# Every third tile of the output pass gets its scaled h added by VectorE instead of by a TensorE identity product

## The diff under test

A tile whose number is 2 modulo 3 (26 of the 79) gets no identity product of h. TensorE closes its bank after the shift row; VectorE adds the bank to the scaled h in `arena`, and the statistics and ScalarE's last pass then read `arena` instead of the bank. In VectorE's program the new addition for tile j + 2 stands ahead of the statistics of tile j + 1 and waits for the bank of tile j + 2. The diff, whole but for the list of semaphores:

```diff
+    semaphore "summed"
...
@@ -249,6 +249,10 @@
         def steady(i, n, least):
 
             return not isinstance(i, int) or n >= least
+
+        def by_vector(j):
+
+            return j % 3 == 2
 
         def zcols(n):
             return zres[:, n * D:(n + 1) * D] if isinstance(n, int) else zres[:, bass.ds(n * D, D)]
@@ -675,10 +679,12 @@
                         pe.wait_ge(S["o_ready"], n - X + 1)
                     if steady(i, n, 4):
                         take_x1(i, j)
-                    pe.matmul(p_out[slot][0:rows, :], ones3[:, 0:rows], shift3, start=False, stop=False)
-                    pe.wait_ge(S["scaled"], n + 1)
-                    pe.matmul(p_out[slot][0:rows, :], ident[0:rows, 0:rows], zcols(n)[0:rows], start=False,
-                              stop=True).then_inc(S["res_ready"], 1)
+                    last = pe.matmul(p_out[slot][0:rows, :], ones3[:, 0:rows], shift3, start=False, stop=by_vector(j))
+                    if not by_vector(j):
+                        pe.wait_ge(S["scaled"], n + 1)
+                        last = pe.matmul(p_out[slot][0:rows, :], ident[0:rows, 0:rows], zcols(n)[0:rows], start=False,
+                                         stop=True)
+                    last.then_inc(S["res_ready"], 1)
 
             node_steps(pe, residual, 0, 0)
 
@@ -829,7 +835,8 @@
                     act.wait_ge(S["nmr_ready"], NT + n + 1)
                     if steady(i, n, X):
                         act.wait_ge(out_stored[slot], 16 * use)
-                    act.activation(out_rows[slot][0:rows], p_out[slot][0:rows, :], ACT.Identity, scale=col(rstd, slot)[0:rows],
+                    rows_in = zcols(n) if by_vector(j) else p_out[slot]
+                    act.activation(out_rows[slot][0:rows], rows_in[0:rows, :], ACT.Identity, scale=col(rstd, slot)[0:rows],
                                    bias=col(nmr, slot)[0:rows]).then_inc(S["o_ready"], 1)
 
             node_steps(act, out_acts, 1, 0)
@@ -1088,6 +1095,9 @@
 
 
             def out_vec(i, j):
+                if by_vector(j + 1) and exists(i, j + 1):
+                    n, slot, use, rows = tile(i, j + 1)
+                    dve.wait_ge(S["summed"], 2 * use + slot // 3 + 1)
                 if exists(i, j + 3):
                     n, slot, use, rows = tile(i, j + 3)
                     if not steady(i, n, X):
@@ -1097,10 +1107,19 @@
                     else:
                         dve.wait_ge(h_patched[slot], 16 * use)
                     dve.tensor_tensor(zcols(n)[0:rows], zcols(n)[0:rows], p_misc[0:rows, :], ALU.mult).then_inc(S["scaled"], 1)
+                if by_vector(j + 2) and exists(i, j + 2):
+                    n, slot, use, rows = tile(i, j + 2)
+                    dve.wait_ge(S["scaled"], n + 1)
+                    dve.wait_ge(S["res_ready"], n + 1)
+                    dve.tensor_tensor(zcols(n)[0:rows], zcols(n)[0:rows], p_out[slot][0:rows, :], ALU.add
+                                      ).then_inc(S["summed"], 1)
                 if exists(i, j + 1):
                     n, slot, use, rows = tile(i, j + 1)
-                    dve.wait_ge(S["res_ready"], n + 1)
-                    row_stats(slot, rows, p_out[slot][0:rows, :])
+                    if by_vector(j + 1):
+                        row_stats(slot, rows, zcols(n)[0:rows])
+                    else:
+                        dve.wait_ge(S["res_ready"], n + 1)
+                        row_stats(slot, rows, p_out[slot][0:rows, :])
                 if exists(i, j):
                     n, slot, use, rows = tile(i, j)
                     reciprocal(n, slot, rows, NT)
```

More of the change, by code:

```diff
@@ L213, in build @@
             "carry0", "rank_step", "row_numbers", "rows_ready", "cols_psum", "same16_step", "same16_ready",
-            "acc_zeroed", "negb_ready", "rows_v", "table_sent", "reloaded", "table_float", "away_ready", "table_clear",
+            "acc_zeroed", "negb_ready", "rows_v", "table_sent", "reloaded", "table_float", "away_ready", "table_clear", "summed",
         )}
```

## What the kernel has to compute

```python
def _layernorm(x, axis=-1, eps=1e-05):
    m = jnp.mean(x, axis=axis, keepdims=True)
    v = jnp.var(x, axis=axis, keepdims=True)
    return (x - m) / jnp.sqrt(v + eps)

# first network: 5,000 edges, 64 paths over 16 segments of 32 columns
contrib = path_coeffs[None, :, None] * x1[:, i1, :] * x2[:, i2, :]      # x1 = x[src], x2 = edge_attr
edge_out = zeros.at[:, i3, :].add(contrib)
x = _layernorm(x + zeros(10000, 512).at[dst].add(edge_out))

# second network
agg = segment_sum(x[src], dst);  indeg = segment_sum(1, dst)
h = where(indeg > 0, agg, x)
h = relu(h @ W.T + b)
h = (h - mean(h, 0)) * rsqrt(var(h, 0) + 1e-05) * gamma + beta          # over the 10,000 nodes
out = _layernorm(x + h)                                                 # x: (10000, 512) float32
```

## The kernel as it stood

| | |
|---|---|
| runs of the kernel before | 944.1, 944.5, 948.89 us; median 944.5 us |
| the profiled execution's own time, its span | 949.13 us, 947.1 us |
| busy over the span | PE 68%, DVE 79%, ACT 46%, POOL 51% |
| DMA moved | 188.69 MB, mean 199 GB/s |
| instructions | 14935 |

### Its profile

The page is one execution under the profiler, slowest core; times in us unless marked ns, Lnnn a source line. Parts: engine busy times, 40 slices in busy tenths (PEclk is TensorE's granted clock), DMA queues, the critical chain, the costliest instruction groups (busy, mean ns, idle before and its releaser), DMA issues. The chain is left out here.

```text
span 947.1 us, 14935 instructions
## 1 busy us (share of the span) xinstructions
PE 646.6 (68%) x2292; PEld 408.9 (43%) x2292; DVE 747.1 (79%) x1763; ACT 431.4 (46%) x976; POOL 487.1 (51%) x463
## 2 busy tenths in 40 slices
PE   0003206406163498888888888987699999999997
PEld 0003204305142376666666776765366533333332
DVE  3678999999977278898998898897587556776775
ACT  3002303413433456666666565665588434444444
POOL 4754847576651244555555455555655443444440
PEclk9999557858777799999999898999799899999999
DMA  6634507618255466666666666663799658888885
GB/s 243 208 96 131 159 13 239 194 29 240 67 143 182 151 216 199 205 225 209 227 218 202 210 212 208 201 213 119 236 289 284 213 172 264 264 274 270 274 280 191
DMA packets 96176, 188.69 MB, mean 199 GB/s; under 512 B 18026, under 2 KB 18232, under 8 KB 95742
## 3 DMA queue, kind: packets, MB, share of 16 engines
q1 hardware_dynamic: 69470, 130.01, 40.0%
q0 software_dynamic: 26656, 58.21, 22.0%
HBM read 129.16 MB, written 83.78 MB: 225 GB/s over the span
## 5 line engine op out<-in xcount | busy, mean ns | idle before, releaser
L951 DVE SCALAR_TENSOR_TENSOR arena<-arena 128x320 f32 (+1 forms) x320 | 154.1, 482 | 35.7 <-issue 12.9
L421 POOL DMA_INDIRECT ring<-sum,node_row x79 | 85.3, 1080 | 150.1 <-DMA ring<-in_x 124.5
L959 DVE TENSOR_TENSOR arena<-arena 128x320 f32 (+1 forms) x320 | 133.7, 418 | 3.5 <-DVE arena L959 1.8
L421 POOL DMA_INDIRECT arena<-sum,node_row x79 | 78.8, 997 | 109.5 <-DVE arena L1099 91.3
L784 ACT ACTIVATE stdv<-mv,epsc 128x1 f32<-128x1 f32 (+1 forms) x158 | 46.4, 294 | 194.2 <-DVE mv L988 194.2
L600 PE MATMUL p_z<-W_hi,x_hi 128*128 128x512 f32 (+1 forms) x316 | 131.4, 416 | 0.0
L601 PE MATMUL p_z<-W_lo,x_hi 128*128 128x512 f32 (+1 forms) x316 | 130.4, 413 | 0.0
L597 PE MATMUL p_z<-W_hi,x_lo 128*128 128x512 f32 (+1 forms) x316 | 98.5, 436 | 46.6 <-DVE x_lo L1007 46.2
L498 POOL TENSOR_TENSOR acc<-acc,sq 128x512 f32<-128x512 f32 (+1 forms) x79 | 102.4, 1297 | 17.2 <-ACT sq L788 15.2
L1035 DVE SCALAR_TENSOR_TENSOR acc<-arena,noedge,acc 128x512 f32<-128x512 f32 (+1 forms) x79 | 102.2, 1293 | 11.5 <-DVE stat L984 3.3
L559 PE MATMUL p_z<-ring,ident 128*128 128x256 f32 x80 | 25.2, 444 | 107.1 <-DMA ring<-in_x,cols_i 105.2
(11 more groups left out here) (171 smaller groups left out, 1411.1 us busy)
## 6 DMA issues: line engine op xcount, KB each, us to landing
ring<-in_x SPq DMA_DIRECT2D x78, 256.0 KB, 2.8
x_d<-ring SPq DMA_DIRECT2D x78, 256.0 KB, 2.9
z_d<-arena SPq DMA_DIRECT2D x78, 256.0 KB, 2.1
ring<-x_d SPq DMA_DIRECT2D x78, 256.0 KB, 3.2
sum<-ring SPq DMA_DIRECT2D x60, 256.0 KB, 4.0
out<-xT SPq DMA_DIRECT2D x26, 256.0 KB, 2.7
out<-WT SPq DMA_DIRECT2D x26, 256.0 KB, 2.6
out<-acc SPq DMA_DIRECT2D x26, 256.0 KB, 2.7
```

What stands on the lines that cost most here:

```text
L421: pool.indirect_dma_start(dest, None, table, bass.IndirectOffsetOnAxis(index[0:rows, at:at + 1], 0), **bounds).then_inc(done, 16)
L951: dve.scalar_tensor_tensor(prod[n % 4].rearrange("p (t s) -> p t s", s=EXT)[:, 0:size, :], part(x_src[k], src, size), coef[:, n:n + 1], pa ...
L959: dve.tensor_tensor(to, to, prod[n % 4].rearrange("p (t s) -> p t s", s=EXT)[:, 0:size, :], ALU.add).then_inc(S["path_step"], 1)
```

## Measured

New time over old: 1.0473, so slower.

The changed kernel took 990.0 us (median of four, 986.0 to 995.2) against 944.7 us: a ratio of 1.0473, with a 95% interval of 1.0415 to 1.0531. It is slower by 45 us. The profiled execution took 990.9 us, its span is 989.1 us. A ratio leaves out single executions more than 1.5% above the fastest of their kernel, so it can differ a little from the quotient of two medians.

A forecast was written before the change was run, and what follows sets the result against it. TensorE bounds the output pass at 2.23 us a tile; with 1.05 us taken from 26 tiles, VectorE (2.06) and the load loop hold it near 2.1, about 0.13 x 79 = 10 us off: likeliest 934.5 us, range 928 to 944.

The forecast's parts named there:

- TensorE bounds the pass, and a product taken from it leaves 1.88 us a tile: Output pass: TensorE's three products take 2.23 us a tile; taking 1.05 us from 26 tiles, 27 us, leaves 1.88.
- The addition costs 0.69 us of VectorE, which at 2.06 us a tile becomes the bound: VectorE, output pass: 1.83 us a tile plus 0.69 us every third tile makes 2.06 us; gain at most 13 us.
- The loop over five tiles has 1.3 us of slack, and a later hand-over keeps the pass near 2.1 us a tile: Output pass loads: 1.3 us of slack shrinks to about nothing; near 2.1 us a tile, about 10 us off.
- the way to a slower kernel: Output pass: later hand-over, slower landings stretch five-tile loop 1.2 us or more; tile 2.3 us or more, 950 us; chance 0.08.
- TensorE keeps its full clock: TensorE, output pass: busy 39.3 of 40 us at full clock before; the forecast's sums allow for no fall in clock.
- Loads land in 3.2 us: Output pass loads: with the median 3.2 us to landing, a load is there about 1.3 us before TensorE needs it.

## Review

### Why the prediction was wrong

The prediction said 934.5 us, a gain of 10 us; the kernel took 990.0 us against 944.7. The main cause of the loss is that the loads of x1 lose their lead: VectorE's addition and its wait for the bank, ahead of the statistics of the tile before, hold back the finished tiles that release the next loads, and TensorE then waits for x1. Making every load go out one tile earlier, with all else as changed, brought 990.0 down to 943.2 us (from a ratio of 1.0473 to one of 0.9937); the same edit took only some 4 us from the kernel before. Putting just the wait into the kernel before, with no work moved, took it from 948.6 to 970.3 us (ratio 1.0236).

**TensorE bounds the pass, and a product taken from it leaves 1.88 us a tile.** The length was right (1.05 us), the worth was not. With every third product left out and nothing added, the kernel took 949.6 us against 947.5 us by the medians (ratio 0.9941, interval 0.989 to 0.9991), and its output pass 178.5 us against 178.1. TensorE was 98% busy in the kernel before, but the loop from a load of x1 through the products, VectorE, ScalarE and the store to a later load was already as long as its work: in the chain of the kernel with the products left out it took 2.36 us a tile in one stretch, with a landing of 4.5 us. Nor did the gain come once the loads had more lead: with each load issued one tile earlier, the changed kernel took 943.2 us and the unchanged one 943.0 us.

**The addition costs 0.69 us of VectorE, which at 2.06 us a tile becomes the bound.** It measured 0.69 us. VectorE's work wasn't the bound: from 820 to 900 us it was busy 26 to 28 of 40 us in the changed kernel, less than before (28.7). It waited for banks: ahead of the additions it stood idle for 57.9 us over the pass.

**The loop over five tiles has 1.3 us of slack, and a later hand-over keeps the pass near 2.1 us a tile.** This is the step that failed. The delay was seen (the statistics wait for the bank and for the addition), but it was set against a loop of five tiles, with a slack counted from one ScalarE pass and the median landing of a load. VectorE runs its program in order. Behind the addition of tile n stand the statistics of n - 1, the reciprocal of n - 2, the scaling, the statistics of n and the reciprocal of n - 1, and the loads of tiles n + 3 and n + 4 hang on the two reciprocals. The shortest loop closes after three tiles: loads went out at 861.81, 869.64 and 877.38 us, 7.8 us for three tiles, 2.6 us a tile. The chain that ended last ran round a longer one beside it, 17.25 us for six tiles, 2.88 us a tile, through two statistics in a row and with two long products in it; over the pass a tile took 2.82 us. The same delay was named as the way to a slower kernel, at 950 us and with a chance of 0.08; both were far too low.

**TensorE keeps its full clock.** This was taken for granted in every sum. The granted clock of the pass fell from 1.00 to 0.89 (780 to 930 us). After a wait of 1.95 us for x1, a product of 1.05 us took 1.97 us: most of it ran at 1.2 GHz and not 2.4. The Trainium skill says, in TensorE: Matmul & The Clock Gate, Part 1, that "the default state is throttled, and activity releases the throttle"; the trace agrees, as the granted clock was 1.00 while TensorE was 98% busy and 0.80 in the 17 us behind that wait. Giving TensorE back as much work as it had lost, in a product that nobody reads, restored the clock to 0.97 and took the kernel from 4.7% to 2.9% behind. So, by ratios, about 22 us of the 45 come with the wait alone, and the last 17 or so with the lighter, more often gated TensorE. The 5 us between them, for the addition itself, are not clear of noise, as the intervals of the two ratios overlap (1.0157 to 1.0316 with the wait alone, 1.0254 to 1.0332 with the product that nobody reads). The share of 17 us holds the clock and the longer gaps together; no run parts them. The parts aren't independent either, since one tile of lead in the loads takes away all three.

**Loads land in 3.2 us.** That is the median, and the chain of waits goes by the slow landings. In the kernel before it goes, from 780 to 930 us, through at least four landings of 3.8 to 4.6 us, each with a wait of TensorE of 0.3 to 0.7 us behind it, so the slack of 1.3 us was already used up at these places. One of them:

```profile
858.44 4.55 DMA ring<-x_d
```

In the changed kernel the median went to 3.4 us, and the landings in its chain took from 2.6 to 5.3 us, 4.1 to 4.3 us ahead of most of the long products. In the 4.2 us of one of these the DMA engines were busy 92%, from 780 to 930 us 67%. Finished tiles come in bunches after each added one, and so do stores and loads; that the bunches make the landings slow fits this, but no run tests it.

Two things stay open. One is why moving the addition to the end of VectorE's step gave back only about half of the loss (969.6 us, a ratio of 1.0202). The chain of that kernel shows a loop of six tiles in 15.8 us, with the addition and two products stretched by 1.7 us in it; that fits, but no run took the clock out of it. The other is why the changed kernel with earlier loads is no faster than the unchanged one with them, though TensorE has less to do. Its chain shows a loop of eight tiles in 17.8 us, 2.23 us a tile, with a landing of 4.26 us; from 860 to 900 us VectorE was busy 33.3 of 40 us and the DMA engines 88%, and no run parts the three.

### What to carry to other kernels

Before taking work from an engine that looks 98% busy, follow the loop from the load of a buffer to the release that lets the next load go, for every path through the in-order engines, and divide its length by the number of tiles it spans: if that is near the engine's time per tile, the removal brings nothing. A wait for tile n placed ahead of work for tiles n - 1 and n - 2 in an in-order program can take that many tiles of lead from the loops through it. The cheap test for such a loss is to issue the loads one tile earlier, in the kernel before as well: if the time falls much more in the changed kernel (some 50 us here, against 4), the lead was missing and not the engine.

### What the runs showed of the hardware that was not expected

- TensorE's clock fell behind some waits of about 2 us and not behind others. In the changed kernel, after 1.95 us of idle time, an x1 product took 1.60 us and the next h product 1.97 us, against 1.10 and 1.06 us after a wait at full clock. The stretches before and behind the start of that fall:

```profile
861.00:877.00 16.00, 12.13 (x25) 3.48 (x25) 11.41 (x34) 5.91 (x12) 5.96 (x6) 0.97 0.72 235
877.00:894.00 17.00, 14.58 (x27) 4.32 (x26) 9.69 (x30) 4.99 (x11) 5.96 (x6) 0.80 0.68 222
```

With the addition last in VectorE's step, waits of 2.21, 2.26 and 2.42 us were each followed by products at full clock (1.10, then 1.12 or 1.13 us), and the granted clock of the 10 us behind the longest of them was 1.00. So the length of one wait doesn't tell whether the clock falls:

```profile
894.99 1.10 PE L656 MATMUL p_z<-ring,ident 128*128 128x512 f32 x2 [2.42 <-DMA ring<-x_d]
...
896.34 1.13 PE L685 MATMUL p_z<-arena,ident 128*128 x2
```

- More work for TensorE made the changed kernel faster: 977.3 us with a product added that nobody reads, 990.0 us without it (ratios 1.0293 and 1.0473).
- A landing can be slow though the DMA engines stand idle a third of the time in the stretch around it: 871.44 to 875.65 us, DMA share 0.92 at 299 GB/s, with a share of 0.67 from 780 to 930 us. The Trainium skill, in DMA: Bandwidth & Descriptors, Latency and other measured facts, has the latency of HBM grow with load; the 4.17 us at a share of 0.92, against 2.55 us at 0.77 for the load of 861.81 us, agree in direction, though these runs don't part latency from queueing, and the slowest landing of that chain (5.25 us at 793.22 us) had a share of only 0.83.
